# Reading the adapter numbers once, loading A and B ahead of the bounce write, and swapping two transposes

**Trace summary.** One profiled execution on the slowest core, in us unless ns is written; L12 is line 12 of the kernel. 1 busy time (PEld: TensorE's weight loads), 2 busy tenths in 40 slices (PEclk: granted clock), 3 DMA queues, 4 the chain that ended last, 5 costly groups with the idle time before them and its releaser, 6 DMA issues.

```text
span 787.6 us, 14538 instructions
## 1 busy us (share of the span) xinstructions
PE 733.2 (93%) x4192; PEld 646.6 (82%) x4192; DVE 576.8 (73%) x1151; ACT 171.8 (22%) x343; POOL 167.8 (21%) x114
## 2 busy tenths in 40 slices
PE   1696869999999999999999999999999999999997
PEld 1685758888888888888888888888888888888886
DVE  4959746787777777877777788777777877777762
ACT  2441212221222222212222221122222212222200
POOL 4601112212122222121222211112222121222210
PEclk9898798999999999999999999999999999999999
DMA  9735454566765555667655566665554676655551
GB/s 199 149 96 159 121 152 147 143 181 190 196 191 154 166 162 144 189 193 196 171 165 164 154 161 193 193 193 161 164 162 139 188 194 194 178 164 165 160 170 54
DMA packets 123347, 130.28 MB, mean 165 GB/s; under 512 B 12738, under 2 KB 106947, under 8 KB 123332
## 3 DMA queue, kind: packets, MB, share of 16 engines
q1 hardware_dynamic: 122756, 129.57, 59.1%
q10 hardware_dynamic: 576, 0.52, 0.3%
HBM read 79.70 MB, written 50.33 MB: 165 GB/s over the span
## 4 chain that ended last, share of the span: by engine, by line
SPq 39%; DVE 27%; issue 17%; DMA 8%; PE 6%; DVEq 1%; ACT 1%; POOL 0%; ACTq 0%; POOLq 0%
SPq L227 19%; SPq L244 11%; DVE xl L723 9%; DMA b_raw<-in_L_cond_lora_B_w 7%; SPq L254 5%; DVE s L732 5%; DVE a_turned L751 3%; SPq L264 3%; DVE res L918 2%; DVE res L924 2%; PE edge L568 2%; PE main L568 2%; DMA w_raw<-in_L_cond_base_weight 2%; DVE b_split L773 1%; PE right L568 1%
## 5 line engine op out<-in xcount | busy, mean ns | idle before, releaser
L568 PE MATMUL right<-wh,xh 128*128 128x512 f32 (+1 forms) x528 | 208.9, 396 | 16.6 <-DVE t L810 16.5
L568 PE MATMUL prod<-t,s 128*128 128x512 f32 x720 | 169.1, 390 | 0.7 <-DVE res L911 0.7
L442 POOL TENSOR_TENSOR s<-xl,s 128x1024 fp32r<-128x1024 f32 x30 | 72.3, 2410 | 438.5 <-PE right L568 426.1
L568 PEld LDWEIGHTS prod<-t,s 128*128 128x128 f32 x720 | 135.4, 188 | 29.8 <-DVE res L911 1.1
L568 PE MATMUL edge<-wh,xh 128*128 128x288 f32 x512 | 147.7, 298 | 0.0
L568 PE MATMUL main<-wh,xh 128*128 128x288 f32 x512 | 147.0, 296 | 0.0
L764 DVE STREAM_TRANSPOSE b_turned<-b_raw 128x256 f32<-128x256 f32 x64 | 42.7, 675 | 107.3 <-DMA b_raw<-in_L_cond_lora_B_w 107.3
L568 PEld LDWEIGHTS right<-wh,xh 128*128 128x128 f32 x528 | 101.8, 193 | 17.6 <-DVE t L810 16.7
L568 PEld LDWEIGHTS edge<-wh,xh 128*128 128x128 f32 x512 | 96.3, 192 | 21.4
L433 POOL TENSOR_TENSOR s<-xh 128x1024 fp32r<-128x1024 f32 x30 | 73.0, 2432 | 143.1 <-PE prod L568 97.1
L568 PEld LDWEIGHTS main<-wh,xh 128*128 128x128 f32 x512 | 95.3, 189 | 0.1
(11 more groups left out here) (82 smaller groups left out, 984.5 us busy)
## 6 DMA issues: line engine op xcount, KB each, us to landing
x_raw<-in_x SPq DMA_DIRECT2D x256, 128.0 KB, 3.3
out<-res SPq DMA_DIRECT2D x64, 512.0 KB, 2.8
b_moving<-b_bounce SPq DMA_DIRECT2D x192, 128.0 KB, 3.3
b_bounce<-b_split SPq DMA_DIRECT2D x64, 256.0 KB, 3.0
a_raw<-in_L_cond_lora_A_w SPq DMA_DIRECT2D x128, 64.0 KB
b_raw<-in_L_cond_lora_B_w SPq DMA_DIRECT2D x128, 64.0 KB, 1.8
w_raw<-in_L_cond_base_weight SPq DMA_DIRECT2D x12, 256.0 KB, 10.9
w_raw<-in_L_cond_base_weight ACTq DMA_DIRECT2D x4, 128.0 KB, 4.9
```

The lines of the kernel that those rows point to most:

```text
L442: nc.gpsimd.tensor_tensor(s4[:, :, :], xl[:, 0].bitcast(F32), s2[:, :, :].bitcast(F32), ALU.subtract).then_inc(s4_ready, 1)
L568: return nc.tensor.matmul(bank, stationary, moving, start=first, stop=last, skip_group_check=True)
```

**Old kernel.**

| what | value |
|---|---|
| median of three runs | 787.03 us (786.24 to 787.96) |
| the profiled execution, its own time | 789.31 us |
| its span in the profile | 787.6 us |
| TensorE busy | 733.2 us, 93% |
| VectorE busy | 576.8 us, 73% |
| VectorE idle ahead of the B transposes (line 764) | 107.3 us |
| TensorE busy from 150 to 780 us | 623.47 us of 630.00 |
| the chain that ended last, shares | SyncE's queue 39%, VectorE 27%, issue 17%, DMA 8%, TensorE 6% |
| granted TensorE clock, 115 to 120 and 120 to 125 us | 0.57 and 0.74 |

**Task.**

```python
# x (128, 64, 1024), ids (128,), W (1024, 1024), bias (1024,)
# lora_A (32, 16, 1024), lora_B (32, 1024, 16), all float32
result = einsum('bsd,od->bso', x, W) + bias
h = einsum('bsd,brd->bsr', x, lora_A[ids])
out = x + result + einsum('bsr,bor->bso', h, lora_B[ids])
```

**Patch.** Loading A and loading B become one function that reads the two adapter numbers of a tile once; the loads are now issued in the order A, B of tile 0, A, B of tile 1. In the loop they stand ahead of the bounce write instead of behind it. VectorE transposes A of the next pair where it transposed B, and B where it transposed A. The part before the loop keeps the order of loads and writes and gets only the merged function.

```diff
-            def load_a(p, t, first=False):
+            def load_adapters(p, t, first=False):
                 chosen = adapters(p, t)
                 if not first:
                     sp.wait_ge(a_is_turned, 2 * (p - 1) + t + 1)
...
-
-            def load_b(p, t, first=False):
-                chosen = adapters(p, t)
                 if not first:
                     sp.wait_ge(b_is_turned, 2 * (p - 1) + t + 1)
...
             write_b(2, 0)
             write_b(2, 1)
-            load_a(3, 0)
-            load_a(3, 1)
-            load_b(3, 0)
-            load_b(3, 1)
+            load_adapters(3, 0)
+            load_adapters(3, 1)
             store(1, 1, 0)
             store(1, 1, 1)
...
                 if two_more:
                     load_x(p + 2, 0)
                     load_x(p + 2, 1)
+                if two_more:
+                    load_adapters(p + 2, 0)
+                    load_adapters(p + 2, 1)
                 if one_more:
                     write_b(p + 1, 0)
                     write_b(p + 1, 1)
-                if two_more:
-                    load_a(p + 2, 0)
-                    load_a(p + 2, 1)
-                    load_b(p + 2, 0)
-                    load_b(p + 2, 1)
                 store(p, b, 0)
                 store(p, b, 1)
...
                 if one_more:
-                    turn_b(p + 1, 0)
-                    turn_b(p + 1, 1)
+                    turn_a(p + 1, 0)
+                    turn_a(p + 1, 1, again=True)
                 dve.wait_ge(p7_done, seven)
                 dve.wait_ge(u2_ready, seven)
                 nc.vector.tensor_tensor(res[:, b, 1, 0:HALF], prod[0][:, :], res[:, b, 1, RIGHT],
                                         ALU.add).then_inc(u3_ready, 1)
                 if one_more:
-                    turn_a(p + 1, 0)
-                    turn_a(p + 1, 1, again=True)
+                    turn_b(p + 1, 0)
+                    turn_b(p + 1, 1)
                 dve.wait_ge(p5_done, seven)
```

More of the change, by code:

```diff
@@ L289, in _ @@
             sp.wait_ge(ids_step, 4)
[L290 to L293, removed]
+            load_adapters(0, 0, True)
+            load_adapters(0, 1, True)
             load_x(1, 0)
@@ L305, in _ @@
             read_b(0, 1, True)
[L306 to L309, removed]
+            load_adapters(1, 0)
+            load_adapters(1, 1)
             load_x(2, 0)
@@ L313, in _ @@
             write_b(1, 1)
[L314 to L317, removed]
+            load_adapters(2, 0)
+            load_adapters(2, 1)
             store(0, 0, 0)
```

**Outcome.** New time over old: 0.9823, so faster.

The kernel after takes 773.34 us (median of four runs, 772.29 to 774.31) against 787.43 us of the kernel before on the same chip: the ratio is 0.9823, 95% interval 0.9805 to 0.9841, or 14 us less. The profiled execution of the kernel after took 772.29 us, with a span of 770.6 us; its span is 17.0 us under that of the profile before, so the two profiles lie a little further apart than the medians. In the kernel after the lines of TensorE, VectorE and ScalarE are 13 less than in the kernel before (568 is 555, 572 is 559, 764 is 751); SyncE's are 3 less (254 is 251, 264 is 261) or the same (244).

A forecast was written before the change was run, and what follows sets the result against it. The prediction took TensorE to bound the loop, SyncE and VectorE almost level; 6.0 us of steady waits, about 3.9 of the first pair's wait and an estimated 2 for the clock made 12 us: 775 us, range 769 to 781.

The forecast's parts named there:

- TensorE bounds the loop, with a ring at almost the same pace beside it: In the loop, TensorE sets the pace; SyncE and VectorE, waiting on each other in turn, run almost as slowly.
- The second reading of the numbers costs 3.7 us a pair: In SyncE's loads, reading the adapter numbers again before the B loads costs 1.85 us, twice a pair, 3.7 us.
- 3.9 us of the first loop pair's wait of 7.5, from the reads alone: In the first loop pair, dropping the repeated reads saves TensorE about 3.9 of 7.5 us; loads still follow a write.
- B lands during the pair before it is wanted: In the loop, loads no longer wait behind the bounce write, so B arrives a pair early and VectorE's 1.78 us wait goes.
- It reaches the h split: In the loop, VectorE without its B wait gets to the h split before TensorE's h, and TensorE keeps its own pace.
- the write moves some 8 us later: In the loop, the bounce write goes some 8 us later, harmlessly, since its read-back is wanted only in the next pair.
- 6.0 us of steady waits: From 150 to 780 us, TensorE's waits at the h transpose, 22 places, 6.0 us in all, counted as gain.
- An estimated 2 us for the clock after the first loop pair's wait: After the first loop pair's wait, a shorter wait should cost less time at reduced clock: an estimated 2 us gained.
- The sum: Whole kernel: 6.0, about 3.9 and an estimated 2 us make 12 us gained, 775 us; chance of faster 0.90.
- Slower through B between the third and fourth sums: In VectorE's order, B transposes there could delay the h split 0.1 us in each of 30 pairs: 790 us; slower 0.04.

**Why the prediction was right, and what in it was not.**

**The main cause.** In the kernel before a ring set the pace of the loop: SyncE wrote the bounce, read adapter numbers and issued the loads behind that write; VectorE stood for B, then made the sums and the B split that the next write waits for. It took 22.68 us a pair, while TensorE alone needs 22.22. Both waits of the ring stand in the kernel before, from 150 to 770 us (total us, times, longest):

```profile
DVE b_turned L764 <- DMA b_raw<-in_L_cond_lora_B_w: 93.5, 54, 2.2
SPq L263 <- DVE b_split L773: 19.3, 27, 4.9
```

That is two waits of VectorE for B (one for each tile) and one of SyncE for the B split in each of 27 pairs. Three single edits show it, each of which takes something out of the ring: with the numbers read once (and so A and B loaded tile by tile) and nothing else changed the kernel took 774.45 us, with the loads put ahead of the write alone 776.48 us, with the two transposes swapped alone 776.35 us, against 789.14 us of the kernel before beside them; all three have 22.22 to 22.23 us a pair. And with the h split moved ahead of the low B parts in the old kernel, which puts it into the ring, the pair took 23.27 us and the kernel 805.05 us. The two waits follow: in each of the three faster kernels one of them is all but gone (no wait for B with the numbers read once; one wait for the B split with the loads first, and one with the swap), and with the h split moved forward both grew, to 128.3 and 31.9 us. So in the steady loop the change is three cures for one excess of 0.46 us a pair; their gains don't add, since any one makes TensorE the limit. The first loop pair, where TensorE had one long wait, gave another 3.7 us.

**TensorE bounds the loop, with a ring at almost the same pace beside it.** Near, but the other way about: the ring was the slower of the two, by 2%, and so it was the ring that bounded the loop; TensorE's 93% busy hid it. The ring that the prediction named is the right one, and so the cure held.

**The second reading of the numbers costs 3.7 us a pair.** Priced a little high: from the start of a pair's A loads to the end of its B loads SyncE took 10.00 us before (508.20 to 518.20) and 6.67 after, 3.3 us less. The prediction counted the gap ahead of the B loads, 1.85 us, twice; the one between the B loads of the two tiles is shorter, about 1.5 us (the 3.19 us of all four less twice the 0.86 us that two of them take in the kernel after). Either price is far above the excess, and taking the second reading out alone brought pairs of 22.23 us.

**3.9 us of the first loop pair's wait of 7.5, from the reads alone.** The size was right and the reason only in part: the wait went to 3.8 us, 3.7 less, but with the numbers read once alone to 4.7 (2.8 less) and with the transposes swapped alone to 6.0 (1.5 less). The swap, for which the prediction had no gain, gave part of it.

**B lands during the pair before it is wanted.** Right: in the kernel after the last B load of a pair is issued by 517.29 us (516.43 + 0.86), VectorE transposes that B in the next pair, and it has no wait for B from 150 to 770 us, where it had 93.5 us. It reaches the h split (which makes the operands of TensorE's transpose of h) before TensorE's h, as forecast: it stands 1.34 us for it. But that the write moves some 8 us later was wrong. Against TensorE's transpose of h the write stood 0.93 us ahead (505.38 and 506.31) and now stands 0.66 us behind (517.48 and 516.82): 1.6 us. SyncE no longer runs late, so the transfers ahead of the loads start earlier in the pair: the x loads 11.8 us ahead of that transpose (504.99) instead of 5.5 (500.77).

**6.0 us of steady waits.** This term was too small: the steady pairs gave back 13.0 us. The sum took the listed idle time as the price of the late h split. In the profile a listed wait begins where the matmul before it is reckoned to end, but matmuls overlap, so the lost time begins sooner. TensorE's timeline of the kernel before, around the h transpose:

```profile
505.74 0.29 PE L568 MATMUL main<-wh,xh 128*128 128x288 f32 x1
505.87 0.29 PE L568 MATMUL edge<-wh,xh 128*128 128x288 f32 x1
506.31 0.31 PE L572 MATMUL prod<-ident,h_split 128*96 128x128 f32 x1
...
506.69 0.29 PE L568 MATMUL main<-wh,xh 128*128 128x288 f32 x1
```

and of the kernel after:

```profile
516.55 0.29 PE L555 MATMUL main<-wh,xh 128*128 128x288 f32 x1
...
516.82 0.27 PE L559 MATMUL prod<-ident,h_split 128*96 128x128 f32 x1
...
517.16 0.30 PE L555 MATMUL main<-wh,xh 128*128 128x288 f32 x1
```

Idle before the transpose is 506.31 - (505.87 + 0.29) = 0.15 us; but from one "main" to the next it is 0.95 us before and 0.61 after, a loss of 0.34 us. Over all pairs from 150 to 770 us this stretch is 1.05 us on average before and 0.60 after: 0.45 us a pair, the whole excess. The difference of the pairs' lengths would have priced it as well: it needs the same pair without the stall, which the loop of the kernel before did not show. The Trainium skill, Perfetto Trace Analysis, section "Identifying the Most-Contended Engine", says that the busy share of matmuls is no good measure of how near TensorE is to its best, because matmuls are pipelined. This trace agrees: from 150 to 770 us the kernel before shows TensorE busy for 613.47 of 620 us, 1% short of full, and its pairs were 2% too long.

**An estimated 2 us for the clock after the first loop pair's wait.** This term gave nothing. TensorE resumed at half its full clock (0.50, the lower of its two levels, 1.2 of 2.4 GHz) after the shorter wait as after the longer one, and the clock took as long to come back, about 3 us. Windows of 2 us from just before the resumption, which is at 119.56 us before and 115.60 after (length; busy us of TensorE, its weight loads, VectorE, ScalarE, GpSimd; granted clock; DMA share; GB/s), of the kernel before:

```profile
119.30:121.30 2.00, 1.74 (x6) 1.55 (x7) 0.81 (x3) 0.00 (x0) 0.00 (x0) 0.50 1.05 313
121.30:123.30 2.00, 2.00 (x11) 1.82 (x10) 0.30 (x3) 0.56 (x3) 0.00 (x0) 0.69 0.18 55
123.30:125.30 2.00, 2.00 (x12) 1.62 (x11) 1.76 (x8) 0.24 (x1) 0.00 (x0) 1.00 0.12 33
```

and of the kernel after:

```profile
115.36:117.36 2.00, 1.76 (x6) 1.57 (x7) 0.81 (x3) 0.00 (x0) 0.00 (x0) 0.50 0.75 154
117.36:119.36 2.00, 2.00 (x11) 1.81 (x10) 0.40 (x3) 0.66 (x3) 0.00 (x0) 0.74 0.33 98
119.36:121.36 2.00, 2.00 (x12) 1.61 (x11) 1.74 (x7) 0.14 (x1) 0.07 (x1) 1.00 0.11 33
```

(0.69 and 0.74 are windows in which the clock changed between the levels.) The prediction read the clock from fixed slices of 5 us, in which a wait and the slow work after it are mixed.

**The sum.** That 775 us came so near the 773.34 measured is in part luck. Of the 11.9 us summed, the steady pairs were put 7.0 us too low, the clock 2.0 and the first pair 0.2 too high, and 0.3 before the loop was left out: the errors cancel in part and leave 5.1 us, 17.0 in the profiles. The medians, by which the forecast is measured, lie only 14.1 apart, since the profiled execution before was slower than its median (789.31 against 787.43 us) and the one after faster (772.29 against 773.34).

**Slower through B between the third and fourth sums.** The prediction's case of a slower kernel did not come: with B transposed there VectorE's h split is done at 515.48 us and TensorE takes it at 516.82, 1.3 us later.

**What to carry to other kernels.**

When the chain that ended last runs through other engines than the busiest one, compare the pair's length with what the busiest engine needs for its work without a stall: the difference is all that any cure of the other engines can give in that loop, and the first cure that covers it takes it whole. A listed wait of a pipelined engine can understate what the stall costs (here 6.0 us listed, 13.0 lost); count from the start of one like instruction to the next. Order is part of such a ring: work that an engine does after its wait is in the ring, the same work done before the wait is not, and moving the late instruction itself forward can lengthen the ring (here from 22.68 to 23.27 us a pair).

**What the runs showed of the hardware that was not expected.**

How long TensorE stayed at half clock after a wait did not go by the length of the wait. After the 7.5 us wait of the kernel before and after the 3.8 us wait of the kernel after, the clock was back at 1.00 about 3 us after the resumption; after the 4.7 us wait of the run with the numbers read once, which ended at 116.88 us, it stayed at 0.50 for nearly 6 us. The windows of that run (columns as above):

```profile
116.60:118.60 2.00, 1.72 (x6) 1.53 (x7) 0.81 (x3) 0.00 (x0) 0.00 (x0) 0.50 1.01 306
118.60:120.60 2.00, 2.00 (x9) 1.90 (x8) 0.26 (x2) 0.51 (x3) 0.00 (x0) 0.50 0.16 54
120.60:122.60 2.00, 2.00 (x6) 1.52 (x6) 1.06 (x5) 0.28 (x1) 0.00 (x0) 0.50 0.36 104
122.60:124.60 2.00, 2.00 (x12) 1.54 (x11) 1.42 (x4) 0.00 (x0) 0.67 (x1) 0.98 0.07 20
```

Its first loop pair is 2.25 us longer than that of the kernel after (29.92 from 96.22 to 126.14 us, against 27.67), of which the wait explains 0.9. Three more us at half clock, in which TensorE does about half of the work (6 to 9 matmuls in 2 us against 12), would explain about 1.5 more (an estimate). The run with the transposes swapped alone shows the same: its wait of 6.0 us was 1.5 shorter than in the kernel before, but its clock came back only about 5 us after the resumption (0.50, 0.50, 0.66 and 1.00 in windows of 2 us from 118.62), and its first loop pair was only 0.5 us shorter (30.89 from 96.86 to 127.75 us, against 31.38). Each is one profile of one execution, so what sets the length of that stretch is open. The Trainium skill, TensorE: Matmul & The Clock Gate, section "What's actually happening", says that the clock is at half by default and that activity releases it. All these windows agree: the clock is at 0.50 when TensorE resumes after its wait, and it comes back to 1.00 while TensorE is at work.
